# Last stage over pairs of sequences: new engine orders, no barrier at its start, the turn back and the stores in its drain

**Profiler page.** The page is one execution under the profiler, slowest core; times in us unless marked ns, Lnnn a source line. Parts: engine busy times, 40 slices in busy tenths (PEclk is TensorE's granted clock), DMA queues, the critical chain, the costliest instruction groups (busy, mean ns, idle before and its releaser), DMA issues. The chain is left out here.

```text
span 5526.7 us, 116032 instructions
## 1 busy us (share of the span) xinstructions
PE 4848.0 (88%) x45056; PEld 3235.1 (59%) x45056; DVE 3844.0 (70%) x5105; ACT 3559.4 (64%) x6774; POOL 3562.0 (64%) x2258
## 2 busy tenths in 40 slices
PE   6997978886887699999999999989999999999996
PEld 4664767774444356566556656556556556566654
DVE  4552456665999577777777777777777777777774
ACT  2443734444776477777777777777777777777773
POOL 1111212224998878777778777777777778777772
PEclk9998989998999899999999999999999999999997
DMA  0000000002332221232222221222222221221221
GB/s 21 2 2 6 2 12 1 1 1 92 149 148 112 66 59 45 59 74 48 59 58 56 66 59 44 64 69 49 59 57 59 64 59 45 70 66 44 59 58 30
DMA packets 163368, 289.00 MB, mean 52 GB/s; under 512 B 44031, under 2 KB 60166, under 8 KB 158726
## 3 DMA queue, kind: packets, MB, share of 16 engines
q1 hardware_dynamic: 162822, 281.57, 19.4%
HBM read 90.09 MB, written 2.62 MB: 17 GB/s over the span
## 5 line engine op out<-in xcount | busy, mean ns | idle before, releaser
L2759 POOL TENSOR_TENSOR L3f_t<-L3f_raw,L3f_rot 128x512 f32<-128x512 f32 x768 | 959.8, 1272 | 766.3 <-DVE L3f_raw L2627 752.6
L2294 PE MATMUL ps<-L3f_wqkv,all_z 128*128 128x512 f32 x2304 | 1170.1, 604 | 90.0 <-ACT L3f_v L2478 33.7
L2768 POOL TENSOR_TENSOR L3f_raw<-L3f_raw,L3f_rot 128x1024 f32<-128x1024 f32 x384 | 1001.5, 2608 | 0.1
L2776 POOL TENSOR_TENSOR L3f_raw<-L3f_raw,L3f_t 128x1024 f32<-128x1024 f32 x384 | 909.1, 2368 | 7.6
L2610 DVE TENSOR_REDUCE L3f_ss<-L3f_sqr 128x8 f32<-128x512 f32 x768 | 512.4, 681 | 516.7 <-ACT L3f_sqr L2459 509.7
L2627 DVE TENSOR_TENSOR L3f_raw<-ps,L3f_ss 128x512 f32<-128x512 f32 x768 | 514.8, 684 | 230.7 <-ACT L3f_ss L2469 165.1
L2294 PEld LDWEIGHTS ps<-L3f_wqkv,all_z 128*128 128x128 f32 x2304 | 394.8, 191 | 353.4 <-issue 235.2
L2490 ACT ACTIVATE L3f_qz<-ps 64x512 f32<-64x512 f32 x768 | 452.7, 589 | 183.9 <-PE ps L2307 178.2
L2307 PEld LDWEIGHTS ps<-all_ident,L3f_raw 128*128 128x128 f32 x3072 | 352.8, 141 | 370.2 <-issue 341.4
L2307 PE MATMUL ps<-all_ident,L3f_raw 128*128 128x128 f32 x3072 | 480.8, 279 | 76.4 <-DVE L3f_hh L2687 66.6
L2459 ACT ACTIVATE L3f_sqr<-ps 128x512 f32<-128x512 f32 x768 | 450.3, 599 | 130.5 <-PE ps L2294 121.3
(11 more groups left out here) (343 smaller groups left out, 9275.5 us busy)
## 6 DMA issues: line engine op xcount, KB each, us to landing
L3f_vw<-L3f_v SPq DMA_DIRECT2D x1344, 128.0 KB, 2.4
L3a_Bs<-L3a_rows SPq DMA_DIRECT2D x16, 2048.0 KB, 7.1
L3a_Cs<-L3a_rows SPq DMA_DIRECT2D x16, 2048.0 KB, 11.6
L3f_vw<-L3f_v SPq DMA_DIRECT2D x192, 64.0 KB, 2.1
L3f_wqkv<-in_L_ffn_Wqkv SPq DMA_DIRECT2D x24, 256.0 KB, 2.9
L3f_wqkv<-in_L_ffn_Wqkv SPq DMA_DIRECT2D x6, 512.0 KB, 3.5
L3f_wo<-in_L_ffn_Wo SPq DMA_DIRECT2D x48, 64.0 KB, 2.3
out<-all_x SPq DMA_DIRECT2D x1, 2048.0 KB, 8.7
```

The lines of the kernel that those rows point to most:

```text
L2294: p.matmul(PS[:, j % 3, :], Z[:, u % NSEQ, t * P:t * P + P], w, start=True, stop=True).then_inc(proj.sem)
L2759: op = g.tensor_tensor(t[:, :, to], r[:, :, fr], w[:, 1, to].unsqueeze(1).broadcast_to((P, H, WIN)), ALU.mult)
L2768: g.tensor_tensor(r, r, w[:, 0, :].unsqueeze(1).broadcast_to((P, H, HD)), ALU.mult).then_inc(cosined.sem)
L2776: g.tensor_tensor(r, r, t, ALU.add).then_inc(rotated.sem)
```

**Timings so far.**

- measured time: 5523.02 us
- profiled execution, its own time: 5527.99 us
- span of its trace: 5526.7 us
- busy share of the span: PE, DVE, ACT, POOL: 88%, 70%, 64%, 64%
- last stage, first matmul to last addition of the feed-forward: 1813.19 to 5486.8 us
- loop that turns back, store and end: 5486.8 to 5526.7 us
- 2200 to 5400 us: PE, DVE, ACT, POOL busy: 2930.34, 2367.90, 2335.75, 2511.45 us

**Computes.**

```python
x = x + _L3_attn_ref(xn, ...) + _L3_ffn_ref(xn, ...)      # the last of four such lines

def _L3_ffn_ref(x, Wqkv, q_scale, k_scale, Wo, ln_g, ln_b, W1, b1, W2, b2):
    # DIM 128, DEPTH 6, HEADS 16, DIM_HEAD 64, WINDOW 32, INNER 1024, DIM_INNER 341
    def attn_layer(x, Wqkv, qs, ksc, Wo):
        q, k, v = jnp.split(x @ Wqkv, 3, -1)              # to 16 heads of 64
        q = l2norm(q) * qs
        k = l2norm(k) * ksc
        q = q * cos * scale + rotate_half(q) * sin * scale
        k = k * cos * inv + rotate_half(k) * sin * inv
        out = local_attention(q, k, v)                    # window 32, looks one window back
        return out @ Wo
    def ffn_layer(x, g, bln, W1, b1, W2, b2):
        xn = (x - mu) / jnp.sqrt(var + 1e-05) * g + bln
        a, gate = jnp.split(xn @ W1 + b1, 2, -1)
        return a * jax.nn.gelu(gate, approximate=False) @ W2 + b2
    for i in range(DEPTH):
        x = attn_layer(shift_tokens(x), ...) + x
        x = ffn_layer(shift_tokens(x), ...) + x
```

**Patch.** The lists of PE, ACT, DVE and POOL are replaced by lists that cover two sequences each, in another order (that of PE is shown; those of the other three are of the same kind). The lower bound on the sums of squares is taken by a reduction against a row of constants in place of a TENSOR_SCALAR. The first weights are loaded ahead of the small parameters, the rotation tables go through the queue of ACT, fewer buffers are cleared and one of them on DVE, and the barrier is gone. Two sequences at a time are turned back straight from Z: seven of the eight pairs ahead of the last W2 product, each with one addition, and every pair is stored by itself.

```diff
-        ss = self.sb("ss", [P, TILES, 4, UH])
+        ss = self.sb("ss", [P, 2, TILES * 4 * UH])
+        floor = ss[:, 1, :]
+        ri = self.sb("ri", [P, TILES * 4 * UH])
...
+        z_turned, x_done, stored = self.signals(f"z_turned:{FINAL}", f"x_done:{FINAL}", f"stored:{16 * FINAL}")
...
             v = nc.vector
-            v.wait_ge(*got_small.all(l))
+            v.wait_ge(*got_scales.all(l))
...
         def begin():
-            nc.sync.dma_start(rotc[:, :, :, :], d["c_rot"]).then_inc(got_c.sem, 16)
-            lmask = hh[:, 0, 0:TILES * 2 * KEYS].rearrange("p (t b k) -> p t b k", t=TILES, b=2)
-            nc.sync.dma_start(lmask, d["c_local"]).then_inc(got_c.sem, 16)
-            load_small(0)
+            a, v, g = nc.scalar, nc.vector, nc.gpsimd
             for j in range(4):
                 load_qk(0, j)
             load_v(0)
+            a.dma_start(rotc[:, :, :, :], d["c_rot"]).then_inc(got_c.sem, 16)
+            load_scales(0, a)
+            lmask = hh[:, 0, 0:TILES * 2 * KEYS].rearrange("p (t b k) -> p t b k", t=TILES, b=2)
+            nc.sync.dma_start(lmask, d["c_local"]).then_inc(got_m.sem, 16)
+            load_small(0)
             load_wo(0)
             load_w1(0)
             load_w2(0)
-            nc.gpsimd.memset(mean[:, :], 1.0 / P)
-            nc.gpsimd.memset(qz[:, :, :, :, :, :], 0.0)
-            nc.gpsimd.memset(kT[:, :, :], 0.0)
-            nc.gpsimd.memset(vw[:, :, :, :], 0.0)
-            nc.gpsimd.memset(pT[:, :, :, :, :, :], 0.0)
-            nc.vector.tensor_scalar(cmat[:, :], ident[:, :], -1.0 / P, None, ALU.add)
-            nc.vector.wait_ge(got_c.sem, 2 * 16)
-            nc.vector.tensor_copy(lmaskb[:, :, :, :], lmask)
+            g.memset(vw[:, :, 0, :], 0.0).then_inc(zeroed.sem)
+            g.memset(mean[:, :], 1.0 / P)
+            g.memset(kT[:, :, 0:WIN], 0.0)
+            g.memset(qz[:, :, :, :, :, :], 0.0)
+            v.memset(floor, 1e-24)
+            v.tensor_scalar(cmat[:, :], ident[:, :], -1.0 / P, None, ALU.add)
+            v.memset(pT[:, :, :, :, :, :], 0.0)
+            a.preload_act_table_set(EXP_LN)
+
+        def settled():
+            v = nc.vector
+            v.wait_ge(*got_c.at(0, 15))
             rotation(0)
-            nc.scalar.preload_act_table_set(EXP_LN)
-            nc.all_engine_barrier()
+            v.wait_ge(*got_m.at(0, 15))
+            v.tensor_copy(lmaskb[:, :, :, :], hh[:, 0, 0:TILES * 2 * KEYS].rearrange("p (t b k) -> p t b k", t=TILES, b=2))
...
             if 0 <= k < N:
+                if k == 0:
+                    s.wait_ge(*zeroed.at(0))
                 s.wait_ge(*v_out.at(k, 3))
                 if k >= 2:
...
+            def turn_back(u, pairs):
+                if u != N - 1:
+                    return
+                for y in pairs:
+                    if y == 0:
+                        p.wait_ge(*normed.all(u))
+                        p.wait_ge(*v_out.all(u))
+                    if y >= 2:
+                        p.wait_ge(*x_done.at(0, y - 2))
+                    p.wait_ge(*z_out.at(N // 2 - FINAL + y))
+                    for n in range(2 * TILES):
+                        for r, c in halves:
+                            o = c + n % TILES * P
+                            mm = p.transpose(PS[:, 4 * (y % 2) + c, n * HD:(n + 1) * HD], Z[r, 2 * y + n // TILES, o:o + P], ident[r, r])
+                    mm.then_inc(z_turned.sem)
+
+            project_out(2 * i)
+            project(2 * i + 3, "k0b")
+            turn_qk(2 * i + 2, 0, 1)
+            turn_back(2 * i - 1, range(FINAL - 1))
+            ffn_out(2 * i - 1)
+            turn_back(2 * i - 1, range(FINAL - 1, FINAL))
+            turn_qk(2 * i + 2, 0, 2)
+            centre(2 * i)
+            project(2 * i + 3, "v0a")
+            turn_qk(2 * i + 2, 0, 3)
+            variance(2 * i)
+            project(2 * i + 3, "v0b")
+            turn_qk(2 * i + 2, 1, 0)
+            project(2 * i + 3, "q1a")
+            project(2 * i + 3, "q1b")
+            turn_qk(2 * i + 2, 1, 1)
+            scores(2 * i + 2, 0)
+            turn_qk(2 * i + 2, 1, 2)
+            turn_p(2 * i + 1, 0)
+            project(2 * i + 3, "k1a")
+            turn_qk(2 * i + 2, 1, 3)
+            project(2 * i + 3, "k1b")
+            project(2 * i + 3, "v1a")
+            values(2 * i + 1, 0)
+            turn_qk(2 * i + 3, 0, 0)
+            scores(2 * i + 2, 1)
+            turn_qk(2 * i + 3, 0, 1)
+            turn_p(2 * i + 1, 1)
+            project(2 * i + 3, "v1b")
+            project(2 * i + 4, "q0a")
+            turn_qk(2 * i + 3, 0, 2)
+            project(2 * i + 4, "q0b")
+            values(2 * i + 1, 1)
+            project(2 * i + 4, "k0a")
+            turn_qk(2 * i + 3, 0, 3)
+            project_out(2 * i + 1)
+            turn_qk(2 * i + 3, 1, 0)
+            project(2 * i + 4, "k0b")
+            centre(2 * i + 1)
+            project(2 * i + 4, "v0a")
+            turn_qk(2 * i + 3, 1, 1)
+            variance(2 * i + 1)
+            scores(2 * i + 3, 0)
+            turn_p(2 * i + 2, 0)
+            project(2 * i + 4, "v0b")
+            turn_qk(2 * i + 3, 1, 2)
+            project(2 * i + 4, "q1a")
+            project(2 * i + 4, "q1b")
+            values(2 * i + 2, 0)
+            turn_qk(2 * i + 3, 1, 3)
+            project(2 * i + 4, "k1a")
+            scores(2 * i + 3, 1)
+            turn_p(2 * i + 2, 1)
+            project(2 * i + 4, "k1b")
+            project(2 * i + 4, "v1a")
+            ffn_gate(2 * i + 1, 0)
+            values(2 * i + 2, 1)
+            ffn_gate(2 * i + 1, 1)
+            ffn_gate(2 * i + 1, 2)
+            project(2 * i + 4, "v1b")
+            project(2 * i + 5, "q0a")
+            ffn_up(2 * i + 1, 0)
+            ffn_up(2 * i + 1, 1)
+            ffn_up(2 * i + 1, 2)
+            project(2 * i + 5, "q0b")
+            project(2 * i + 5, "k0a")
+            turn_qk(2 * i + 4, 0, 0)
...
-                h = ss[:, i // 2, i % 2 * 2:i % 2 * 2 + 2, :]
+                h = ss[:, :, 2 * i * UH:2 * (i + 1) * UH]
                 v.wait_ge(*ss_in.at(u, 2 * i + 1))
-                v.tensor_scalar(h, h, 1e-24, None, ALU.max).then_inc(ss_max.sem)
+                v.tensor_reduce(ri[:, 2 * i * UH:2 * (i + 1) * UH], h.rearrange("p c n -> p n c"), AX.X, ALU.max).then_inc(ss_max.sem)
 
...
-                                ss[:, t, g, :].unsqueeze(2).broadcast_to((P, UH, HD)), ALU.mult).then_inc(normed.sem)
+                                ri[:, i * UH:(i + 1) * UH].unsqueeze(2).broadcast_to((P, UH, HD)), ALU.mult).then_inc(normed.sem)
...
+            def land(u, pairs):
+                if u != N - 1:
+                    return
+                for y in pairs:
+                    v.wait_ge(*z_turned.at(0, y))
+                    x = self.X[:, 2 * TILES * y:2 * TILES * (y + 1), :].rearrange("p t (c e) -> p c t e", c=2)
+                    z = PS[:, 4 * (y % 2):4 * (y % 2) + 2, 0:2 * TILES * HD].rearrange("p c (t e) -> p c t e", e=HD)
+                    v.tensor_tensor(x, x, z, ALU.add).then_inc(x_done.sem)
+
+            if i > 0 and 2 * i % NSEQ == 8 and 2 * i // NSEQ + 1 < DEPTH:
+                rotation(2 * i // NSEQ + 1)
+            sums(2 * i + 3, "q0b")
+            bounded(2 * i + 3, "q0")
+            norm(2 * i + 3, "q0a")
+            sums(2 * i + 3, "k0a")
+            residual(2 * i)
+            sums(2 * i + 3, "k0b")
+            norm(2 * i + 3, "q0b")
+            bounded(2 * i + 3, "k0")
+            norm(2 * i + 3, "k0a")
+            total(2 * i + 1, 1)
+            norm(2 * i + 3, "k0b")
+            land(2 * i - 1, range(FINAL - 1))
+            ffn_done(2 * i - 1)
+            land(2 * i - 1, range(FINAL - 1, FINAL))
+            sums(2 * i + 3, "q1a")
+            share(2 * i + 1, 1)
+            sums(2 * i + 3, "q1b")
...
         begin()
+        settled()
         for k in range(-1, N + 4):
             sp(k)
-            pe(k)
-            act(k)
-            dve(k)
-            pool(k)
-
...
+        for i in range(-2, N // 2 + 1):
+            pe(i)
+            act(i)
+            dve(i)
+            pool(i)
+        out = self.out.rearrange("b (t p) d -> p (b t) d", p=P)
+        for y in range(FINAL):
+            t = slice(2 * TILES * y, 2 * TILES * (y + 1))
+            nc.sync.wait_ge(*x_done.at(0, y))
+            nc.sync.dma_start(out[:, t, :], self.X[:, t, :]).then_inc(stored.sem, 16)
+        nc.sync.wait_ge(*stored.all(0))
```

More of the change, by code:

```diff
@@ L75, in build @@
             self.eps = self.sb("eps", [P, 1])
-            got_x, got_ident, stored = self.signals("got_x", "got_ident", "stored")
+            got_x, got_ident = self.signals("got_x", "got_ident")
             nc.sync.dma_start(self.X[:, :, :], d["L0_attn_x"].rearrange("b (t p) d -> p (b t) d", p=P)).then_inc(got_x.sem, 16)
@@ L2101, in L3f @@
         N = DEPTH * NSEQ
+        FINAL = NSEQ // 2
         pre = "L3_ffn_"
@@ L2140, in L3f @@
         halves = ((slice(0, HD), 0), (slice(HD, P), 1))
-        NSMALL = 3 + 6 + 6
```

(198 more changed lines are left out.)

18 lines of the change are left out of this document (removed).

**Predicted.** The prediction took the last stage to be bound by TensorE, busy 2930.34 of 3200 us. From 5523 us it took 185 for waits, 12 for the start and 28 for the drain, giving 5298 us, range 5210 to 5410.

**Outcome.** Change in run time: -1.7%.

| | before | after |
|---|---|---|
| measured time, median of 4 runs | 5524.07 us | 5429.48 us (5420.94 to 5435.08) |
| ratio to before | | 0.9827, 95% interval 0.981 to 0.9844 |
| profiled execution, its own time and span | 5527.99 us, 5526.7 us | 5435.08 us, 5433.7 us |
| last matmul instruction of the stage before, start | 1787.7 us | 1808.2 us |
| first matmul of the last stage | 1813.2 us | 1818.6 us |

The kernel became 95 us faster, 1.7%, where 225 us were forecast, and the time lies above the range. The spans differ by 93.0 us, which the marks of the table split up. The unchanged stages took 20.5 us longer in this execution. The start of the last stage (25.5 us before, 10.4 after) gives 15.1 us, its body (3673.6 us before, 3611.4 after) 62.2 us, and what follows the body (39.9 us before, 3.7 after) 36.2 us: 15.1 + 62.2 + 36.2 - 20.5 = 93.0.

The account below looks back on a forecast made before the run.

Parts of the forecast that it names:

- TensorE's five largest waits: Last stage: spread probabilities 118.4 us, gated hidden units 66.6, projection ring 33.7 and 33.4, normal 29.8; 281.9 us in all.
- the term of 185 us: Last stage: with more TensorE work between a product and its use, somewhat more than half of 281.9 us of waits go.
- issues the up-projections two projections and the three gates later than before: Last stage, TensorE's new list: up-projections come later, one reason given for the 185 us of waits to go.
- the chain that frees the projection ring: Last stage: the reduction in place of TENSOR_SCALAR was to take time off this chain; no size of its own.
- 12 us were forecast for the start: Start of the last stage: weights loaded first and no barrier take 12 us off the first matmul's 22.96 us wait.
- 28 us were forecast for the drain: End of the last stage: of the 40 us loop, 28 us go as seven pairs move ahead of the last W2 product.
- The two delays taken at some 6 us each: End of the last stage: seven pairs delay the last W2 product some 6 us; one pair with a small store remains, some 6 more.
- The rival case: Tighter coupling of four engines: a hidden wait surfaces, 3 us in 48 pairs, 144 us, about 5627 us; chance of slower 0.07.

**Why the prediction was wrong.**

**What decided the outcome.** The kernel went from 5524 to 5429 us. The cause of the gain is the exchange of a TENSOR_SCALAR on 16 numbers a row for a reduction, and the start and the drain; the new orders over pairs took a part of it back. The exchange alone, in the kernel before, took 135 us off and gave 5391 us, 38 us faster than the whole change. The new orders with the TENSOR_SCALAR put back gave 5485 us, with the body of the last stage, from its first matmul to its last addition of the feed-forward, as long as before (3672.9 against 3673.6 us). With the reduction in both, the new orders make the body 74.5 us longer (3611.4 against 3536.9).

**Why the orders lost: right that waits go, wrong that nothing takes their place.** The prediction summed TensorE's five largest waits to 281.9 us, among them those for the spread probabilities, for the hidden units and for the ring of projections, and took 185 us of them to go. Four of the five did go, from 252.1 to some 24 us. The fifth, the wait of the turned probabilities for the normal (the last step of the normalisation ahead of the feed-forward, which frees their PSUM bank), rose from 29.8 to 233.2 us. In ScalarE's new order the root that the normal needs stands right behind the first value of a later sequence, a part of its V projection, which ScalarE copies out of PSUM into a single buffer. So ScalarE waits until the 16 copies of V of the sequence before have left that buffer, and these were issued one by one over 11.78 us. Each pair of sequences so lost 5 us in the mean: some 3 to 5 us in most, and 13 to 14 us in the five at a change of layer, where the loads of the next weights Wo stand ahead of the copies on the same queue. With that one value moved behind the spread of the probabilities, the kernel took 5219.8 us; with half of the copies left out and the order untouched, it took 5162.6 us. Both show the same chain from two sides. The step of the prediction that failed is the term of 185 us for waits that go with nothing set against them, because the orders were read for TensorE alone; the body of the last stage became 62 us shorter instead. How far a product stands from its use in TensorE's list says nothing on whether the engine that carries it over is itself held up by a transfer.

Two smaller points of that reading do not hold either. The prediction said that the new list of TensorE issues the up-projections two projections and the three gates later than before; in the list before they stood behind just as many. And not all of the four waits went by the orders: with the reduction alone, in the kernel before, the wait for the hidden units was gone and the two of the ring fell from 67.1 to 10.1 us, while the 118.4 us for the spread probabilities stayed at 117.9.

**The clock, a term that was not in the sum.** The prediction left the granted clock at the 1.00 of the kernel before. After each of its longer waits TensorE ran at 0.50, its lower level, for some 3 to 6 us, and over the body of the last stage the granted clock was 0.96. With half of the copies left out it was 0.99, and 70 of the 258.6 us by which the body was then shorter are not waits for the normal. TensorE was busy at the lower level for 42 us of the body before the change, 213 us after it and 62 us with half of the copies; at half speed, the step from 42 to 213 us cost some 85 us, an estimate. So a wait of 5 us costs more than 5 us.

**The reduction: named, but not sized.** The prediction said that it takes time off the chain that frees the projection ring, and gave it no number of its own; it is worth 135 us with the orders before and 56 us with the new ones. The rows for it were in the trace of before: the TENSOR_SCALAR took a median of 468 ns and up to 3370 ns for 16 numbers a row, and ScalarE waited 155.0 us for it. What made it slow is GpSimd: 236 of the 384 took over 250 ns, and all 236 ended within 0.1 us of the end of a GpSimd instruction. In the trace before, one of them starts at 1845.28 us, after a GpSimd multiplication that started at 1844.58 us and took 2.34 us, and ends at 1846.95 us, just after it. In the Trainium skill, "SBUF — State Buffer", section "Who interferes with whom", a tensor_scalar of DVE can enter a mode that shares a port pair with GpSimd, where the later one waits for the whole instruction of the other, while a tensor_reduce on trn2 never contends. The traces agree: 186 ns in the median and at most 191 ns for the reduction.

**Start and drain: right, and somewhat too small.** 12 us were forecast for the start and 15.1 came (first matmul 10.4 us after the last of the stage before, in place of 25.5). 28 us were forecast for the drain (the turn back and the stores at the end). What follows the body fell from 39.9 to 3.7 us, and 3.5 us went into turning seven pairs ahead of the last W2 product, so 33 us came. The two delays taken at some 6 us each were 3.5 and 3.7 us.

**The rival case.** The prediction named one: a hidden wait that surfaces at 3 us in each of 48 pairs and makes the kernel slower. Such a wait did surface, at 5 us, and the kernel was faster all the same, because the waits that went and the reduction were worth more.

**A difference that is not of the change.** In the profiled execution after the change the stages before the last one, which are the same code, took 20.5 us longer. Between 70 and 100 us TensorE was busy throughout in both traces, but finished 293 matmuls before and 136 after. Eight matmuls of one form show why (start us, us), first before, then after the change:

```profile
75.03 1.13 PE L316 MATMUL ps<-L_km,L_qm 32*128 32x256 f32 x8
```

```profile
95.05 2.08 PE L314 MATMUL ps<-L_km,L_qm 32*128 32x256 f32 x8
...
114.25 1.13 PE L345 MATMUL ps<-L_qm,L_km 32*128 32x256 f32 x8
```

After the change eight such matmuls took 2.08 us until 100.57 us and 1.13 us from 114.25 us on, a ratio near that of the two levels of the clock; in the trace before, 1.13 us is reached at 58.19 us. The granted clock reads 1.00 there in both, but the first record of it after the change begins at 109.5 us, so that this reading rests on no record. The 200th instruction of DVE starts at 142.0 us before and at 161.9 us after, 19.9 us later, so nearly all of the 20.5 us arose here. The three profiled variants of the kernel after the change finished 295 to 300 matmuls in the same stretch, so this belongs to that one execution. Why the clock rose later in it stays open.

**What to carry to other kernels.**

When the orders of several engines are rewritten, follow each transfer through the engine that waits for it, and look at what stands behind that wait in the same list: here one line of ScalarE ahead of a short root cost 210 us. A tiny operation with a wide spread of durations (16 numbers a row, 174 to 3370 ns) is a contention to be priced by itself, and a change of several parts should be split by runs before its orders are judged, as its parts don't add. Beside a wait of TensorE stands the time at the lower clock that follows it.

**What the runs showed of the hardware that was not expected.**

- The same bound on 16 numbers a row takes 186 ns as a reduction and 468 ns in the median, 3370 ns at most, as TENSOR_SCALAR beside a busy GpSimd. In the new orders the latter grew to 862 ns in the median and 3867 ns at most. All that took over 250 ns, 236 of 384 before and 317 of 384 in the new orders, ended within 0.1 us of the end of a GpSimd instruction: how much is lost depends on where GpSimd stands at that moment.
- A wait of 4.60 us was enough for TensorE to come back at 0.50, and the 8 turns after it took 1.94 us in place of 1.04 to 1.09.
- 16 copies on one queue took 11.78 us to issue, and the last landed 2.08 us later. The issues, not the transfers, were the longer part. Where 8 loads of weights stood ahead of them on the queue, TensorE's wait grew from some 3 to 5 us to 13 to 14 us.
